# All 33 weight chunks decoded on TensorE with two table entries and 64 rows on the partitions

**Trace summary.** How to read it: one execution, slowest core, us unless ns; L and a number is a source line. 1 busy time by engine, 2 the same in 40 slices (tenths; PEclk the granted TensorE clock), 3 DMA queues, 4 the chain that set the end, 5 groups by cost and what they waited for, 6 DMA issues and landing times.

```text
span 848.6 us, 13577 instructions
## 1 busy us (share of the span) xinstructions
PE 775.5 (91%) x5584; PEld 389.9 (46%) x5584; DVE 545.0 (64%) x1073; ACT 324.3 (38%) x526; POOL 179.1 (21%) x121
## 2 busy tenths in 40 slices
PE   2779898778979799999999979999999999999988
PEld 1334443435434344554555445555454455444443
DVE  6858768997989998666865547556735746521100
ACT  6534443745655654443423233324131333212210
POOL 1153201132112100313443013514400212102210
PEclk9999999989999999999999999999999999999999
DMA  8201213211221203212012631102116010410011
GB/s 316 81 22 49 75 51 111 88 38 38 64 63 36 84 4 149 100 50 63 19 58 63 201 103 58 39 25 62 40 40 235 1 51 0 162 38 1 1 37 63
DMA packets 57868, 58.90 MB, mean 69 GB/s; under 512 B 21097, under 2 KB 35946, under 8 KB 57806
## 3 DMA queue, kind: packets, MB, share of 16 engines
q1 hardware_dynamic: 57806, 58.04, 21.6%
HBM read 43.34 MB, written 14.68 MB: 68 GB/s over the span
## 4 chain that ended last, share of the span: by engine, by line
PE 70%; DVE 14%; issue 7%; DMA 3%; ACT 3%; POOL 1%; SPq 1%; POOLq 0%; DVEq 0%; ACTq 0%
PE cb L995 32%; PE fb L995 16%; PE cb L1016 9%; DVE x3T L831 3%; DVE dec L778 3%; PE qb L1103 2%; PE fb L1049 2%; PE qb L1121 2%; PE fb L1056 1%; DMA xa<-xperm 1%; PE fb L1065 1%; PE qb L1000 1%; PE qb L1088 1%; DMA x_dram<-xa 1%; PE qb L1130 1%
## 5 line engine op out<-in xcount | busy, mean ns | idle before, releaser
L1016 PE MATMUL cb<-x3T,dec 128*128 128x512 f16 x640 | 156.6, 401 | 40.6 <-DVE x3T L831 40.4
L1016 PEld LDWEIGHTS cb<-x3T,dec 128*128 128x128 f16 x640 | 63.4, 102 | 124.1 <-DVE x3T L831 32.3
L995 PE MATMUL cb<-down,hT 128*128 128x512 f16 (+1 forms) x462 | 103.1, 379 | 2.7 <-POOL hT L547 2.7
L531 POOL TENSOR_TENSOR rn<-rn,mhalf 128x24 f32<-128x24 f32 x16 | 71.5, 4468 | 145.4 <-DVE rn L861 145.4
L995 PE MATMUL cb<-x3T,gate_h 128*128 128x512 f16 (+1 forms) x312 | 94.0, 383 | 5.5 <-DVE sil L980 5.4
L547 POOL TENSOR_TENSOR hT<-sil,hT 128x512 f16<-128x512 f32 (+1 forms) x44 | 51.7, 1176 | 203.5 <-ACT hT L617 203.5
L995 PE MATMUL cb<-x3T,up_h 128*128 128x512 f16 (+1 forms) x312 | 92.8, 379 | 0.0
L995 PE MATMUL fb<-wqkv_h,xnT 128*128 128x512 f16 x256 | 82.4, 383 | 0.0
L831 DVE TENSOR_SCALAR x3T<-onehot_src 128x512 f16<-128x512 f16 x320 | 70.1, 285 | 8.4 <-PE cb L1016 8.0
L995 PEld LDWEIGHTS cb<-down,hT 128*128 128x128 f16 (+1 forms) x462 | 44.7, 98 | 55.5 <-POOL hT L547 3.5
L617 ACT ACTIVATE hT<-sil 128x512 f16<-128x512 f32 (+1 forms) x44 | 27.7, 629 | 87.8 <-DVE sil L975 87.8
(11 more groups left out here) (164 smaller groups left out, 1207.3 us busy)
## 6 DMA issues: line engine op xcount, KB each, us to landing
xa<-xperm SPq DMA_DIRECT2D x16, 256.0 KB, 3.7
xa<-xnat SPq DMA_DIRECT2D x4, 1024.0 KB, 5.2
x_dram<-xa SPq DMA_DIRECT2D x16, 256.0 KB, 3.2
sil<-x_dram SPq DMA_DIRECT2D x16, 256.0 KB, 2.7
out<-sil SPq DMA_DIRECT2D x16, 256.0 KB, 2.1
dec<-sideT SPq DMA_DIRECT2D x3, 1024.0 KB, 5.6
dec<-side SPq DMA_DIRECT2D x3, 1024.0 KB, 6.7
dec<-x_dram SPq DMA_DIRECT2D x3, 1024.0 KB, 5.4
```

Source lines behind the costliest of these rows:

```text
L531: nc.gpsimd.tensor_tensor(rn[:], rn[:], mhalf[:], ALU.pow).then_inc(rn_ready, 1)
L995: last = T.matmul(dst, a, b, start=start and n == 1, stop=stop and n == total)
L1016: last = T.matmul(cb[:, a, :], diag[a][:, 4 * m + v, :], onehots[:, 4 * (g % 2) + v, :], start=m + v == 0, stop=4 * m + v == LUT - 1)
```

**Old kernel.**

- median of 3 runs: 852.5 us (850.99 to 853.8)
- the profiled execution: time / span: 850.35 / 848.6 us
- PE (TensorE) busy: 775.5 us, 91%
- DVE (VectorE) busy: 545.0 us, 64%
- ACT (ScalarE) busy: 324.3 us, 38%
- POOL (GpSimd) busy: 179.1 us, 21%
- mean granted clock of TensorE: 0.982
- bytes moved: 58.90 MB

**Computes.**

```python
def _ghost_linear(x, idx, lut):
    w = lut[idx]                       # gate_idx, up_idx: 1376 x 512; down_idx: 512 x 1376
    return jnp.einsum('bsh,oh->bso', x, w)

def _L0_ffn_ref(x, lut, gate_idx, up_idx, down_idx):
    gate = _ghost_linear(x, gate_idx, lut)
    up = _ghost_linear(x, up_idx, lut)
    h = jax.nn.silu(gate) * up
    return _ghost_linear(h, down_idx, lut)

x = x + _L0_attn_ref(_layernorm(x), Wq, bq, Wk, bk, Wv, bv, Wo, bo, rand_matrix)
x = x + _L0_xattn_ref(_layernorm(x), side, ctx)
x = x + _L0_ffn_ref(_layernorm(x), lut, gate_idx, up_idx, down_idx)
```

**Change tried.** Stream d is gone, and stream e decodes all 33 chunks. The partitions hold 64 rows of the chunk twice, the upper copy with 1 subtracted from its indices, so one compare with an even number v marks entry v below and entry v + 1 above, and one matmul adds both entries. The table operand has 128 columns: 64 that give the high part and 64 that give the low part. A chunk of 128 rows is two halves of 64 rows, side by side in a source of 1024 columns: 8 compares of 1024 columns, 8 matmuls for each half, each half in a PSUM bank of its own. ScalarE copies high and low part of each half out, four copies for a chunk. The one-hot masks get a ring of four places in place of two, the source two buffers, and each index chunk is loaded twice, once for each half of the partitions. MERGE is a new order of the same steps around the new stream.

```diff
-ONEHOT = 20
-PICKED = CHUNKS - ONEHOT
+RING = 4
+PAIRS = LUT // 2
+R = P // 2
...
-def onehot_steps():
     yield "diagonals", 0, 0
-    for k in range(ONEHOT):
-        yield "compact", k, 0
+    yield "compact", 0, 0
+    for k in range(CHUNKS):
+        if k + 1 < CHUNKS:
+            yield "compact", k + 1, 0
         for q in range(GROUPS):
             yield "onehot", k, q
         yield "weight", k, 0
+        for q in range(2):
+            yield "second", k, q
+        yield "weight", k, 1
...
+                for v in range(2):
+                    rows = onehot_raw[k % 2][R * v:R * v + R]
+                    if k < GU_CHUNKS:
+                        u, w = k // 2, k % 2
+                        sp.dma_start(rows.rearrange("r (x n) -> r x n", x=2 * KD)[:, :, 0:WIDTH[u]],
+                                     (gidx, uidx)[w].rearrange("(x r) n -> r x n", r=R)[:, :, P * u:P * u + WIDTH[u]]).then_inc(
+                                         onehot_idx[k % 2], 16)
...
+                    left = min(R, rows - R * m)
+                    for part, (dst, ready) in enumerate(((dh, weight_hi), (dl, weight_lo))):
+                        src = cb[R * part:R * part + left, m, :]
...
+                        nc.scalar.activation(dst[R * m:R * m + left], src, ACT.Copy).then_inc(ready, 1)
...
-                    if g >= 2:
-                        dve.wait_ge(onehot_used, g - 1)
-                    for v in range(4):
-                        last = V.tensor_scalar(onehots[:, 4 * (g % 2) + v, :], onehot_src[:], float(4 * m + v), None,
-                                               ALU.is_equal)
+                    if g >= RING:
+                        dve.wait_ge(onehot_used, g - RING + 1)
+                    for v in range(2):
+                        last = V.tensor_scalar(onehots[:, g % RING, v, :], onehot_src[:, b % 2, :], float(2 * (2 * m + v)), None, ALU.is_equal)
...
-                    for a, ready in enumerate((weight_hi, weight_lo)):
-                        if m == 0 and b:
-                            pe.wait_ge(ready, b)
-                        for v in range(4):
-                            last = T.matmul(cb[:, a, :], diag[a][:, 4 * m + v, :], onehots[:, 4 * (g % 2) + v, :],
-                                            start=m + v == 0, stop=4 * m + v == LUT - 1)
-                    last.then_inc(onehot_used, 1)
+                    if m == 0 and b:
+                        pe.wait_ge(weight_hi, 2 * b - 1)
+                        pe.wait_ge(weight_lo, 2 * b - 1)
+                    for v in range(2):
+                        last = T.matmul(cb[:, 0, :], table[:, 2 * m + v, :], onehots[:, g % RING, v, 0:DEC],
+                                        start=m + v == 0, stop=2 * m + v == PAIRS - 1)
+                    if m == GROUPS - 1:
+                        last.then_inc(half_ready, 1)
+                elif kind == "second":
+                    if m == 0 and b:
+                        pe.wait_ge(weight_hi, 2 * b)
+                        pe.wait_ge(weight_lo, 2 * b)
+                    for i in range(2):
+                        g = GROUPS * b + 2 * m + i
+                        for v in range(2):
+                            n = 2 * (2 * m + i) + v
+                            last = T.matmul(cb[:, 1, :], table[:, n, :], onehots[:, g % RING, v, DEC:2 * DEC],
+                                            start=n == 0, stop=n == PAIRS - 1)
+                        last.then_inc(onehot_used, 1)
```

More of the change, by code:

```diff
@@ L43 @@
 DEC = 512
-ONEHOT = 20
-PICKED = CHUNKS - ONEHOT
+RING = 4
 GROUPS = 4
-SETUP_P = 5
+PAIRS = LUT // 2
+R = P // 2
+SETUP_P = 7
 DOWN_PIECES = ((0, 4), (4, 8), (8, OC))
 MERGE = (
[L51 to L62, removed]
@@ new lines @@
+    "AAweeAeeeeAeAAAAAAAeeeAAeAeeewAeeeeAAeeeAAmmAeeeeeeemmAmAmmmmwAAmeemeeAeemAmAeememmeemmAAmmeAeeeemeeeeeeeeeemm"
+    "eeeAmmeeeemeAmeeeeeeeeeeeemeAeeeememmeeeeemeeeeeemeemeemememeeemememmmemmeeeemweeeeeeeweweeeweeeeeeeeeeBwwwwBB"
+    "eewweeBewwBBBBBeBeeweeweeeeBeeeeBeeBeweeeweeBBwBewwBeneeBwwneeeeeeewwwwneeeeeewweeeeeeeeeweewneeeeeeeewwwwenee"
+    "eeeeeeBBnwwwwwwwenwwnwwBnBneeeewneweBeeeeeeeeeeBewBennnwwnwwwwnBeBneeeeewneewweeeeeeeeeweneeeeneeeeweeBweeeeee"
+    "wweeeeeewewBwnwwewwnBewewwnnewneeeeennweexeBneeeeeneneeeneeewneeeeneenwweeeeneenewwwenewwwwwnnnxnwwwwnnnwwwxwf"
@@ new lines @@
+    "xxxfffxfxfxxffxCCxfxfCfffCfCCCCCCfCxxCxfffCCffxCfxxfCCofffxooCxfoCxxfxxxxfoxofxxxoxfxxfxCxxxoCffxxxxfxxCffxxox"
+    "xxxoxxoooCxxxxxfCxfofoxoffoxfoCxCxfCfoCoxCfoxfoCxffffooxfxfxxxxoxyCfffofxxoxfxfxffxxxofoooxxxofooxoxoxfoxxfoxf"
+    "fxxoxfoxxofooyoyyfyfxyffyDyfyffyyyfyDfDyyDyDDyDDDDDyffDfDyyDDfffDyDggggygypgypyyypgypyypgyDDgpyypyyggpyygpDgyD"
+    "gDgppgygDDyypypgyyggggpgypyyDgyygyypDpDypyyyyyygpDgpDggyggypggpgyyggggppygggygygyypggyggDyypygggpygpDpgypgyygp"
+    "gpgggggpyyyyyygpgppgggggpypyyyzpygpypgygpyygpgygypyygggggzggyzzggzgzzzzhhhzzzzzzhzhhhhhzhhzhhhzhhhhhhzhzhzhhzh"
@@ L65, in prepare_steps @@
+    "zhzhhhzzhzzhzzhzhzzzhhzhzhhhzzzhzzzhhhhzzzzzhzzhhzhzhhzzzzzhhhhhzzhhzhhhzzhhzhzzzhzzhhzzhzzhhzzzzzzhzzhzhzzzzh"
+    "hhhzhhhzzzzzhzzzhzhhiiiiiiiiiiiiiiiiiiiiiiiiiiiiiiiiiiiiiiiiiiiiiiiiiiiiiiiiiiiiiiiiiiiiiiiiiiiiiiiiiii")
 def prepare_steps(b):
@@ L125, in ffn_steps @@
         yield "y", j, m
+QuantBuffers = namedtuple("QuantBuffers", "bx4 bw4 hidden ctx_sb mixed wrow wT operands intsT")
 def decode_steps():
-    for k in range(PICKED):
-        for kind in ("pick1", "odd", "pick2", "masks", "high", "low", "even"):
-            yield kind, k, 0
-QuantBuffers = namedtuple("QuantBuffers", "bx4 bw4 hidden ctx_sb mixed wrow wT operands intsT")
-def onehot_steps():
     yield "diagonals", 0, 0
-    for k in range(ONEHOT):
-        yield "compact", k, 0
+    yield "compact", 0, 0
+    for k in range(CHUNKS):
+        if k + 1 < CHUNKS:
+            yield "compact", k + 1, 0
         for q in range(GROUPS):
@@ L150, in streams @@
 def streams():
-    named = {"d": decode_steps(), "e": onehot_steps()}
+    named = {"e": decode_steps()}
     for b in range(B):
@@ L198, in decoder_kernel @@
         lut_sb = sb("lut_sb", [P, LUT], F32)
-        lut_d = sb("lut_d", [P, LUT // 2], F32)
-        onehot_src = sb("onehot_src", [P, DEC], F16)
-        lut_split = sb("lut_split", [P, 2, LUT], F16)
+        lut_pair = sb("lut_pair", [P, PAIRS], F32)
+        lut_split = sb("lut_split", [P, 2, PAIRS], F16)
+        rows2 = sb("rows2", [P, R], F32)
+        parity = sb("parity", [P, 1], F32)
         phalf = sb("phalf", [P, KD], F32)
@@ L241, in decoder_kernel @@
         dec = sb("dec", [P, 3 * 4 * DEC], F32)
-        dec_even, dec_odd = (dec[:, 4 * DEC * a:4 * DEC * (a + 1)].rearrange("p (e n) -> p e n", e=4) for a in range(2))
-        diag = [dec[:, (8 + 2 * a) * DEC:(10 + 2 * a) * DEC].bitcast(F16).rearrange("p (v n) -> p v n", v=LUT) for a in range(2)]
+        onehots = dec[:, 0:8 * DEC].bitcast(F16).rearrange("p (i v n) -> p i v n", i=RING, v=2)
+        table = dec[:, 8 * DEC:9 * DEC].bitcast(F16).rearrange("p (v c) -> p v c", v=PAIRS)
+        onehot_raw = [sil[:].rearrange("p a s -> p (a s)").bitcast(I32), dec[:, 10 * DEC:12 * DEC].bitcast(I32)]
         def tiles(a, dt=F32):
@@ L356, in weight_target, with onehot_words, onehot_loads @@
             return down_h[0:WIDTH[o], o, :], down_l[0:WIDTH[o], o, :], WIDTH[o], D
[L358 to L369, removed]
+        def onehot_words(k):
+            return onehot_raw[k % 2].bitcast(U16)[:, 0:4 * DEC:2]
+        def onehot_loads(k):
+            return 32 * (k // 2 + 1) + (32 if k == CHUNKS - 1 else 0)
         def ffn_bank(j, n):
@@ L388, in _ @@
         def _(sp):
[L389 to L394, removed]
             def load_onehot_idx(k):
-                if k >= ONEHOT:
+                if k >= CHUNKS:
                     return
@@ L400, in load_onehot_idx @@
                     sp.wait_ge(compact_ready, k - 1)
[L401 to L409, removed]
+                for v in range(2):
[5 more added lines that the diff above has]
+                                         onehot_idx[k % 2], 16)
+                    elif WIDTH[k - GU_CHUNKS] == P:
+                        sp.dma_start(rows.rearrange("r (a n) -> r a n", a=2),
+                                     didx[P * (k - GU_CHUNKS):P * (k - GU_CHUNKS) + P, :].rearrange("(a r) n -> r a n", a=2)).then_inc(
+                                         onehot_idx[k % 2], 16)
+                    else:
+                        for a in range(2):
+                            left = min(R, WIDTH[k - GU_CHUNKS] - R * a)
+                            first = P * (k - GU_CHUNKS) + R * a
+                            sp.dma_start(rows[0:left, DEC * a:DEC * a + DEC], didx[first:first + left, :]).then_inc(onehot_idx[k % 2], 16)
             def start():
                 sp.dma_start(lut_sb[:], lut.rearrange("(a n) -> a n", a=1).broadcast_to([P, LUT])).then_inc(lut_in, 16)
-                load_idx(0)
                 load_onehot_idx(0)
@@ L446, in step @@
```

(131 more changed lines are left out.)

31 lines of the change are left out of this document (6 added, 25 removed).

**After the run.** Change in run time: -3.3%.

The kernel after takes 824.4 us, the kernel before 853.2 us in the same runs; the ratio is 0.967, with a 95% interval of 0.962 to 0.971, so about 28.5 us are gone (24 to 33). The profiled execution has a span of 819.6 us, against 848.6.

The account below looks back on a forecast made before the run. The prediction took the decoding stage, with TensorE carrying the chain and VectorE nearly as full, to decide the change: 852.5 - 25 (TensorE) - 8 (shorter waits) = about 820 us, between 802 and 841.

Parts of the forecast that it names:

- 112 matmuls fewer take 24 to 27 us off the chain: Decoding stage, TensorE: 640 decode matmuls become 528, one every 0.22 us, saving 24 to 27 us on the engine carrying the chain.
- VectorE's work falls by 40 us or more, at 89 to 119 us of compares: Decoding stage, VectorE: about 159 us of old work goes, 264 double-width compares cost 89 to 119 us, at most 150.
- 8 us for shorter waits: Decoding stage: TensorE's 40.4 us of waiting for compares shrinks, but the attention and quantisation chain stays; 8 us counted.
- The sum of 820 us: Whole kernel: 852.5 less 25 for TensorE and 8 for waits, about 820 us.
- ScalarE neutral: Decoding stage, ScalarE: 74.4 us of table pairs go; 132 evictions replacing 40 and wider index copies give about that back.
- way to 866 us: Decoding stage: half of 66 half chunks' two 0.6 us ScalarE bank reads unhidden, 40 us against 26 won; slower overall: chance 0.07.
- The second stage unchanged: From the first gate product on: TensorE is busy 499.8 of 513 us and the change touches nothing there.

**Why the time came out as forecast, and why the reason given for it did not.**

**The measured outcome and its cause.** The kernel went from 853 to 824 us, and nearly all of it (26.2 us of the profiled spans' 29) in the stage in which the weights are decoded between attention and quantisation steps. That stage is held by TensorE and VectorE together, in the fixed order in which every engine takes its steps: relief of one alone mostly turns into waiting for the other. The change relieves both, TensorE of 112 decode matmuls and VectorE of 47 us of busy time. In the kernel before, 112 decode matmuls less gave 7 us, and TensorE waited 11.7 us more; the predicated copies of the old second way of decoding, cut from 56 to 7 us of VectorE, gave 4, and VectorE's wait for TensorE's matmuls grew from 8.0 to 25.6 us; both cuts together gave 18. By the ends of the intervals the two alone make at most 15 us and both together at least 14, so that they add up to more than their sum is likely but not beyond doubt.

Going back from the new kernel the prices differ. With 120 spare compares, one ahead of each pair of compares, (39 us of VectorE's busy time) it took 850.6 us, and the whole gain was gone; with 45 spare reductions behind the chunks (48 us) it took 843.3 us, 19 to 21 us of the gain; with TensorE's 112 matmuls put back it took 827.4 us, only 3 to 7. (The lower figures compare the median times, the higher ones the ratios to the kernel before in the same runs.) So in the new kernel VectorE's load is the tighter one. This is no fixed share of the gain: in the kernel before, with the other engine relieved, TensorE's cut was worth 14 us and VectorE's 10 to 12. The spare work also does not stand where the picks stood that the change took away.

**112 matmuls fewer take 24 to 27 us off the chain: wrong, this is the step that failed.** The forecast gave TensorE's saving as won one for one, because TensorE carries the chain of waits before and has nearly the most busy time. The number of matmuls and their pace were right, and the busy time fell by 22.3 us. But taken alone the 112 matmuls were worth 7 us in the kernel before and 3 to 7 in the new one: in the kernel before, idle time grew by 11.7 us as VectorE did not come any sooner; and putting them back into the new kernel let idle time shrink by 9.3 us. TensorE was idle 44 us of the stage before, so its work alone did not set the stage's length.

**VectorE's work falls by 40 us or more, at 89 to 119 us of compares: right.** The compares took 93.6 us, and VectorE's busy time in the stage fell by 47 us.

**8 us for shorter waits: mis-sized.** Inside the stage TensorE's waits for compares did shrink, by 12 us, but its other waits grew by 8, and its idle time fell by only 3.9 us. By what it costs to give VectorE's work back, the relief of VectorE is worth 19 to 28 us in the new kernel; 8 was counted since attention's chain stays. Idle time elsewhere in the stage did not shelter VectorE's work: with three compares for a pair in place of two, TensorE waited 0.40 us at pair after pair, 34.5 us in place of 13.6, while VectorE was idle 55 us of the stage. Half of the extra compares cost 8 to 10 us, so there is no free amount of that size.

**The sum of 820 us** came within 4.4 us, and that is luck in part: the two terms, 25 us for TensorE and 8 for VectorE, are wrong as prices of one relief each, one too high and the other too low, and their sum has the size of a relief of both engines.

**ScalarE neutral: right.** Its busy time in the stage went from 170.9 to 175.7 us. The forecast's way to 866 us, TensorE waiting for ScalarE's two reads of each bank, did not happen: TensorE waited 1.2 us in all for these reads (0.7 and 0.5). The code lets one bank be filled while the other is emptied.

**The second stage unchanged: right**, 512.9 and 510.4 us.

**What stays open.** The kernel before with both cuts took 832.2 us, 8 to 10 us more than the new one, although TensorE and VectorE are busy nearly as long (257.5 and 224.3 us against 254.1 and 223.3). In the two profiles the lower clock alone accounts for some 9 us: it stood for 44.4 us of the stage in place of 20.5, and TensorE idled 6.1 us more. What made the difference in waits and clock, the new order, the form of the decode or the four places for masks, was not taken apart. The new decode with the old order of the other steps, its own steps spread by equal shares, took 920 us; it shows that this order does not fit the decode, and not what the new order is worth.

The section "Identifying the Most-Contended Engine" of "Perfetto Trace Analysis" in the Trainium skill says to optimise first the engine with the highest occupancy, but for TensorE to judge by the busy share of weight loads and by MFU (the share of peak arithmetic), since matmul busy time misleads. The case agrees with that exception. By matmul busy time TensorE would come first in the new kernel's stage (254.1 of 294.4 us, 86%, against VectorE's 223.3, 76%); its weight loads are busy 121.4 us, 41%, and by that share VectorE comes first (MFU was not worked out). In this kernel one more microsecond of VectorE's busy time cost 0.4 to 0.7 us (19 to 21 for 48, 26 to 28 for 39), and one of matmul work at its pace 0.1 to 0.3 (3 to 7 for 24). In the kernel before the same measure also names VectorE (84% against 42%), and yet relief of VectorE alone gave 4 us: a ranking of the engines says nothing of what relief of one alone will give.

**What to carry to other kernels.**

Where two engines share a stage at 84 and 86% of its time, in a fixed order, the busy time that one of them loses is no forecast of the gain: ask how much idle time it has there, and expect that a saving on one engine alone turns mostly into waiting unless the other is relieved too. To learn what an engine is worth, give its work back in the fast kernel and take it out of the slow one, since the two answers can differ; the chain of waits and the change of its busy time name an engine, but not a price. When the steps of one stream change in number and kind, do not spread them over the old order by equal shares: here that cost 96 us.

**What the runs showed of the hardware.**

The granted clock of TensorE moved with how TensorE was kept at work. In the decoding stage of the profiled executions it was 0.96 in the kernel before, 0.94 with 112 matmuls fewer or with the predicated copies cut, 0.93 with both, 0.97 in the new kernel and 0.98 there with 112 matmuls more, and 0.85 in the run that was idle 102.9 us of 391. One kernel varies by itself, so the whole span's clock over all executions is the safer reading: 0.976 to 0.984 in the kernel before, 0.970 to 0.978 with 112 matmuls fewer, 0.969 to 0.979 with both cuts, 0.977 to 0.988 in the new kernel, 0.992 to 0.998 there with the matmuls put back, 0.933 to 0.939 in the run with the old order. With the copies alone cut it was 0.974 to 0.980, which overlaps with the kernel before. A decode matmul of 512 columns reads 379 ns as a rule and up to 635 in these stretches, at the lower of the clock's two levels, 1.2 and 2.4 GHz.

The second thing is the end of a row of matmuls. One record lasts 0.38 us, but the next matmul starts 0.216 us after it, so eight in a row read 1.89 us, and two that stand alone read 0.60 us. More breaks therefore make TensorE look busier: with the extra compares between the pairs its busy time grew by 7.6 us with the same matmuls and the same 20.5 us at the lower clock. In the other direction, 112 matmuls of 0.216 us each, 24 us, put back into the new kernel, added only 16.6 us of busy time: the lower level stood for 13.7 us in place of 20.5, and there were 30 breaks in place of 46. Work that fills TensorE's idle time was cheaper here than its own length, and work on VectorE that broke up TensorE's rows cost more than the idle time that it made.
